# Second attention's output product and last MLP of a two-layer vision tower: a pair's tokens in three full tiles, ten late tokens a pair, MLP groups of 512 columns

## The chip, the cores and the metric

The kernel runs on one core of one Trainium2 chip. The metric is the device time of one execution in microseconds, the median of three runs. TensorE (PE), VectorE (DVE), ScalarE (ACT), GpSimd (POOL) and SyncE (SP) each run their own list of instructions in order and meet through semaphores; SP issues the transfers here. Rows come from one profiled execution; "PEld" is TensorE's loading of the stationary operand.

## The reference

64 images of 3 x 224 x 224 become 196 patches each, and with a class token 197 tokens of 192 numbers. The stream `h` (64 x 197 x 192) then passes four stages, each added to it:

```python
h = _L0_tok_ref(x, ...)                          # patches @ W.T + b, class token, positions
h = h + _L0_attn_ref(_layernorm(h), ...)         # first 64 tokens attend to the rest
h = h + _L0_ffn_ref(_layernorm(h), ...)          # 192 -> 768 -> 192, tanh gelu
h = h + _L1_attn_ref(_layernorm(h), ...)         # 12 heads of 64, softmax over 197, then out @ W_0
h = h + _L1_ffn_ref(_layernorm(h), ...)          # quantised 192 -> 768 -> 192, exact gelu, clip
```

In the second attention `out` (197 x 768 an image) times `W_0` (768 x 192) is the output product. In the last MLP every token is quantised, multiplied with `w1`, passed through gelu, clipped, quantised, multiplied with `w2` and scaled. Every token is on its own in both, so tokens of different images can be processed together.

## The kernel before

Everything stays in SBUF from the patches to the output. `h` has for each image two slots of 128 rows (one token a row): the first holds tokens 0 to 127, the second the 69 others (`ROWS = (128, 69)`). Four stages follow one another: `embed_attend`, `mlp_0`, `attention_1`, `mlp_1`. The change touches the last two.

**attention_1** treats one image a round, in a loop over images (two rounds a turn, the first and last ones written out). Each engine has its own order of steps as a list: `PE_ORDER`, `ACT_ORDER`, `DVE_ORDER`. `x` is the transpose of the normalised tokens, `q0` to `q5` the products that make queries and keys, `v0` to `v3` the values, `s0` to `s5` the scores of two heads each, `t0` to `t5` the transposes of the probabilities, `m0` to `m5` the mixing with the values, `w` the output product. A mark ' means the step is done for the next image, ^ for the one before. In a round TensorE does, around `w`: `s4 w^ t2 s5 q5' v0' t3 m1 v1' v2' s0' t4 x''`. VectorE does `m4 t1 n'' q4' r3 w^ r4 t2 q5' m5`, where `m` is the row maximum of scores, `r` the reciprocal of the sums, `t`, `q`, `v`, `o` the lower halves of the f16 split, and `w` the addition to `h` and the statistics for the next norm. GpSimd multiplies the probabilities of a step by the reciprocals (two operations a step, `p0` to `p5`). SP waits for three query and key products and then issues eight transfers that stack them (`qst`, `kst`), twice an image (`d0`, `d1`); `s0` to `s2` wait for the first eight, `s3` to `s5` for the others.

For `w`, TensorE takes image by image 128 and then 69 tokens as the stationary operand, and for each 6 x 3 matmuls of 192 columns: 36 an image. Whether a tile has 128 or 69 tokens, a matmul streams the 192 columns of `W_0`.

**mlp_1** treats two images (394 tokens) a step, two steps a turn of its loop. TensorE transposes the quantised tokens (8 transposes), makes six chunks of 128 hidden rows by 394 columns (12 matmuls), and from them the output in four token tiles of 128 and 69 rows (8 matmuls of 192 columns each). ScalarE does for each chunk a gelu out of PSUM (L1537) and a rounding copy (L1527), VectorE a clip between them (L1480), and the norm (L1461), rounding (L1467), the clip of the transposed tokens (L1472) and the scaling of the output (`finish`, L1487). GpSimd adds the stream, SP stores two blocks a step (L1511). `finish` of a step waits until the stores of two steps ago are done.

`keep_working` issues matmuls whose result nobody reads; they stand in places where TensorE would wait.

Of the kernel before, what the change touches and what calls it, by code (L numbers as in the profile page):

```python
# [18 lines left out]
F32 = mybir.dt.float32  # L19
# [29 lines left out]
PARTS = ((0, 0), (0, 1), (1, 0))  # L49
EMBED_CHOICES = (96, 144, 192)  # L50
# [3 lines left out]
def build(nc, A, out):  # L54

    n_img = A["x"].shape[0]
    with ExitStack() as ctx:
        def sb(name, shape, dt=F32):
# [9 lines left out]
            "mean_a1": sb("mean_a1", [P, 1]),  # L68
            "mean_a2": sb("mean_a2", [P, 1]),
# [992 lines left out]
def attention_1(nc, S, n_img):  # L1062
# [48 lines left out]
    with ExitStack() as ctx:  # L1111
        sb, ps, sem = stage_tools(nc, ctx)
        xn = sb("b_xn", [P, 2, 2 * P])
        xt = sb("b_xt", [P, 3, SEQ], F16)
# [10 lines left out]
        nmx = [sb(f"b_nmx{r}", [P, 2, 2]) for r in range(2)]  # L1125
        rsum = [sb(f"b_rsum{r}", [P, 2, 2]) for r in range(2)]
        rinv = [sb(f"b_rinv{r}", [P, 2, 2]) for r in range(2)]
# [12 lines left out]
             "b_ot_split", "b_filled", "b_x_ready", "b_q_ready", "b_v_ready", "b_w_ready", "b_h_updated"))  # L1140
        norm_v, norm_s = norm_tables(nc, sb, sem, S, "n2")

# [32 lines left out]
        with nc.Block() as block:  # L1175
            @block.tensor
            def _(pe):
# [3 lines left out]
                last_steps = {("t", 3): 8, ("t", 4): 6, ("t", 5): 3, ("w", 0): 6}  # L1181
# [4 lines left out]
                def step(s, kind, n, img, like, odd):  # L1186
# [6 lines left out]
                    if isinstance(img, int) and img == n_img - 1 and (kind, n) in last_steps:  # L1193
                        if kind == "t":
                            pe.wait_ge(h_updated, img)
                        work(last_steps[kind, n], banks[:, job_bank("w", 0)])
                    if kind == "x":
                        pe.wait_ge(xn_made, img + 1)
                        for c in range(2):
                            x, one = xn[0:ROWS[c], c, :], S["ident"][0:ROWS[c], 0:ROWS[c]]  # L1200
                            t.transpose(out[:, c * P:c * P + ROWS[c]], x[:, 0:P], one)
                            last = t.transpose(out[:, SEQ + c * P:SEQ + c * P + ROWS[c]], x[:, P:2 * P], one)
# [60 lines left out]
                work(9, bank_t[:, 0])  # L1263
# [402 lines left out]
```

## Time and profile before

| | us |
|---|---|
| median of three runs | 2625.82 (2625.82 to 2630.77) |
| span of the profiled execution | 2627.0 |
| TensorE busy | 2499.1 (95%), 27865 matmuls |
| VectorE busy | 2188.3 (83%) |
| ScalarE busy | 2098.1 (80%) |
| GpSimd busy | 1079.7 (41%) |
| output product (L1258), busy | 200.5, 2304 matmuls |
| last MLP: gelu (L1537) and rounding (L1527), busy | 129.7 and 119.1, 192 each |

A line of the timeline gives the start in us, how long it took, engine, line, operation, what is written from what, how many operations are merged into it, and in brackets how long the engine was idle before and who released it. By start times the second attention fills about 787 to 2387 us and the last MLP 2387 to 2627 us. A stretch's row gives the busy time and count of each engine, the granted clock of TensorE (1.00 is 2.4 GHz, 0.50 is 1.2 GHz), the mean busy share of the 16 DMA engines, and what they moved.

### The profile page before, as it was taken

How to read it: one execution, taken by the hardware profiler on the slowest of the kernel's cores; microseconds unless marked ns; L12 is line 12 of the kernel's file. 1: busy time of each engine (PE TensorE's matmuls, PEld its weight loads, DVE VectorE, ACT ScalarE, POOL GpSimd, SP SyncE). 2: the span in 40 equal slices, each digit the busy share in tenths (PEclk: the TensorE clock that was granted, in tenths of full speed). 3: DMA queues.
4: the chain of work that ended last, by engine and by line, in shares of the span. 5: the costliest groups of instructions: out<-in, count | busy, mean ns of one | idle time of the engine just before them, and what ended most of it. 6: DMA issues, size and time to landing. Idle time of an engine off the chain costs nothing. (4 is left out here: it accounts for less than half of the span.)

```text
span 2627.0 us, 83621 instructions
## 1 busy us (share of the span) xinstructions
PE 2499.1 (95%) x27865; PEld 2135.4 (81%) x27865; DVE 2188.3 (83%) x5770; ACT 2098.1 (80%) x6210; POOL 1079.7 (41%) x1501
## 2 busy tenths in 40 slices
PE   5899999999998999999999999999999999998786
PEld 5788867888787888888888888888888888886565
DVE  5766668888867888888888888888888888887997
ACT  4777767777756888888888888888888888886998
POOL 5677733333322333333333333333333333342233
PEclk9999999999999999999999999999999999999999
DMA  6334410000003333333333333333333333330111
GB/s 179 105 110 119 117 28 9 0 0 36 9 1 71 74 80 69 73 79 71 73 77 72 73 76 73 73 75 75 73 73 76 73 72 78 73 71 11 46 41 51
DMA packets 181843, 173.27 MB, mean 66 GB/s; under 512 B 19206, under 2 KB 180432, under 8 KB 181520
## 3 DMA queue, kind: packets, MB, share of 16 engines
q1 hardware_dynamic: 181776, 172.44, 27.7%
q8 instruction: 34, 0.56, 0.1%
q14 instruction: 33, 0.27, 0.0%
HBM read 46.49 MB, written 9.68 MB: 21 GB/s over the span
## 5 line engine op out<-in xcount | busy, mean ns | idle before, releaser
L1404 POOL TENSOR_TENSOR b_pr<-b_pr,b_rinv 128x394 f32<-128x394 f32 (+1 forms) x768 | 626.1, 842 | 990.6 <-DVE b_rinv L1362 990.6
L1299 ACT ACTIVATE b_pr<-b_banks,b_nmx 128x197 f32<-128x197 f32 (+1 forms) x1536 | 627.8, 424 | 37.4 <-DVE b_nmx L1356 28.9
L1356 DVE TENSOR_REDUCE b_nmx<-b_banks 128x2 f32<-128x394 f32 (+1 forms) x768 | 395.8, 557 | 63.2 <-PE b_banks L1224 59.4
L1208 PE MATMUL b_banks<-b_xt,wqkv 128*128 128x197 f16 x3840 | 383.1, 249 | 3.7 <-DVE b_qk L1346 2.4
L1208 PEld LDWEIGHTS b_banks<-b_xt,wqkv 128*128 128x128 f16 x3840 | 317.0, 98 | 35.2 <-issue 18.9
L1234 PE MATMUL b_bank_t<-ident,b_pr 128*128 128x128 f32 (+3 forms) x3072 | 333.8, 250 | 2.8 <-DVE b_pt L1327 2.7
L1224 PE MATMUL b_banks<-b_kst,b_qst 128*128 128x197 f16 (+1 forms) x3072 | 327.3, 249 | 1.6 <-ACT b_pr L1299 1.6
L1299 ACT ACTIVATION_READ_ACCUMULATOR b_pr<-b_banks,b_nmx 128x1 f32 (+1 forms) x1536 | 314.2, 205 | 0.0
L1234 PEld LDWEIGHTS b_bank_t<-ident,b_pr 128*128 128x128 f32 (+3 forms) x3072 | 287.7, 141 | 22.5 <-issue 8.4
L1224 PEld LDWEIGHTS b_banks<-b_kst,b_qst 128*128 128x128 f16 (+1 forms) x3072 | 265.4, 105 | 20.9 <-issue 11.0
L1346 DVE SCALAR_TENSOR_TENSOR b_qk<-b_banks,b_qk 128x394 f16<-128x394 f32 x384 | 216.3, 563 | 56.7 <-ACT b_qk L1284 56.7
L463 PE MATMUL tokens<-tok_w,parts 128*128 128x192 f16 (+1 forms) x2304 | 211.7, 254 | 49.5 <-POOL parts L322 49.5
L1284 ACT ACTIVATE b_qk<-b_banks 128x394 f16<-128x394 f32 x384 | 192.8, 503 | 74.4 <-PE b_banks L1208 72.1
L463 PEld LDWEIGHTS tokens<-tok_w,parts 128*128 128x128 f16 (+1 forms) x2304 | 198.1, 109 | 59.6 <-POOL parts L322 39.7
L1215 PE MATMUL b_banks<-wqkv,b_xt 128*128 128x384 f16 (+1 forms) x1280 | 242.8, 329 | 0.7 <-DVE b_qk L1346 0.4
L954 POOL TENSOR_TENSOR h<-h,fp_bias 69x192 f32 (+3 forms) x128 | 133.5, 1071 | 266.7 <-DVE m_xn L123 266.7
L1270 ACT ACTIVATE b_pt<-b_bank_t 128x394 f16<-128x394 f32 (+1 forms) x384 | 168.9, 494 | 55.0 <-PE b_bank_t L1234 54.2
L322 POOL TENSOR_TENSOR parts<-patches,parts 128x394 f16<-128x394 f32 x192 | 178.6, 959 | 53.7 <-ACT parts L365 53.6
L1258 PE MATMUL b_banks<-wo,b_ot 128*128 128x192 f16 (+1 forms) x2304 | 200.5, 246 | 0.1
L1054 PE MATMUL m_bank_y<-fp,m_hid 128*128 128x192 f16 (+1 forms) x2304 | 195.4, 246 | 1.3 <-DVE h L932 1.3
L1327 DVE TENSOR_TENSOR b_pt<-b_bank_t,b_pt 128x394 f16<-128x394 f32 (+1 forms) x384 | 195.5, 549 | 0.4 <-ACT b_pt L1270 0.4
L1258 PEld LDWEIGHTS b_banks<-wo,b_ot 128*128 128x128 f16 (+1 forms) x2304 | 192.0, 105 | 0.5 <-DVE b_ot L1327 0.5
(244 smaller groups left out, 4904.7 us busy)
## 6 DMA issues: line engine op xcount, KB each, us to landing
b_qst<-b_qk SPq DMA_DIRECT2D x512, 147.8 KB, 2.6
b_kst<-b_qk SPq DMA_DIRECT2D x512, 73.9 KB, 2.3
patches<-in_x SPq DMA_DIRECT2D x64, 588.0 KB, 4.3
out<-z_res SPq DMA_DIRECT2D x32, 192.0 KB
out<-z_res SPq DMA_DIRECT2D x32, 103.5 KB
m_raw_weights<-in_wqkv SPq DMA_DIRECT2D x2, 1152.0 KB, 6.9
m_raw_weights<-in_w SPq DMA_DIRECT2D x2, 576.0 KB, 5.3
h<-in_fc SPq DMA_DIRECT2D x1, 768.0 KB, 5.9
```

The lines of the kernel that those rows point to most:

```text
L463: last = t.matmul(tokens[m][0:ROWS[c], c * D:(c + 1) * D], parts[m][:, pa, k, COLS[c]], tok_w[:, pb, k, :], start=(k == 0 and n == 0), sto ...
L1054: last = t.matmul(bank_y[m][0:ROWS[c], c * D:(c + 1) * D], hid[b][:, pa, f, lo:lo + ROWS[c]], S["fp"][:, pb, f, :], start=(f == 0 and j == ...
L1208: last = t.matmul(out[:, g * SEQ:(g + 1) * SEQ], w[:, (2 * n + g) * P:(2 * n + g + 1) * P], x, start=(j == 0), stop=(j == 4))
L1215: last = t.matmul(out[0:ROWS[c], 0:VH], x[:, COLS[c]], w[:, col:col + VH], start=(j == 0), stop=(j == 4))
L1224: last = t.matmul(banks[0:ROWS[c], c, e * SEQ:(e + 1) * SEQ], qst[:, part, e, n, COLS[c]], kst[:, e, n, :], start=(part == 0), stop=(part ...
L1234: last = t.transpose(bank_t[0:ROWS[kc], kc, e * SEQ + c * P:e * SEQ + c * P + ROWS[c]], pr[n % 3][0:ROWS[c], c, e, COLS[kc]], S["ident"][0 ...
L1258: last = t.matmul(out[0:ROWS[c], c * D:(c + 1) * D], ot[:, pa, f, COLS[c]], S["wo"][:, pb, f, :], start=(f == 0 and j == 0), stop=(f == PA ...
L1299: last = nc.scalar.activation(pr[n % 3][0:ROWS[c], c, e, :], banks[0:ROWS[c], c, e * SEQ:(e + 1) * SEQ], ACT.Exp, bias=nmx[n % 2][0:ROWS[c ...
L1327: return v.tensor_tensor(dst, src, high, ALU.subtract)
L1346: v.scalar_tensor_tensor(out=qk[:, 1, :, n], in0=banks[:, k, 0:2 * SEQ].rearrange("p (g t) -> p g t", g=2), scalar=QK_SCALE, in1=qk[:, 0, ...
L1356: v.reduce_max(nmx[n % 2][0:ROWS[c], c, :], banks[0:ROWS[c], c, 0:2 * SEQ].rearrange("p (e t) -> p e t", e=2), AX.X, negate=True).then_inc ...
L1404: last = nc.gpsimd.tensor_tensor(p, p, inv, ALU.mult)
```

## The change

From the output product on, two images (a pair, 394 tokens) are held in three tiles of 128 and ten late tokens: tile 0 is tokens 0 to 127 of the even image; tile 1 its other 69 and tokens 128 to 186 (59) of the odd one; tile 2 tokens 0 to 127 of the odd one; the late tokens are the odd one's last ten. The late tokens of twelve (or eight) pairs make one more tile: 120, 120 and 80 rows.

- At the start of `attention_1`, behind image 0's transfers, SP issues for each of 32 pairs two SBUF to SBUF copies: 59 rows of `h` into the free rows of the even image's second slot, and ten rows into `hl` (which lies in the projection weights, no longer used). VectorE waits for all of them before `w` of image 0.
- The attention itself runs as before, but an odd image has its tail columns first; `ot` holds both images of a pair side by side, so `w` of an even image takes one tile (18 matmuls), `w` of an odd image two (36). VectorE adds one tile and makes one statistics for an even image, two each for an odd one.
- GpSimd copies for each odd image the late tokens' columns of `ot` away (`k^`, after `p3`). In the last round ScalarE gathers them (`gather_left`, two there and one after it), and TensorE makes three more products of 18 matmuls (`mix_left`), in place of 8 and 6 filler matmuls, and at the very end before 3 filler matmuls (nine before).
- `mlp_1` is written out with no loop: 24 groups of four full tiles (512 columns) and one of the late tiles (320 columns), which is the thirteenth. A store goes out for each piece of a tile: 128, 69, 59 or 10 rows; the group of late tokens has 32 of them.
- Small tiles (`xn`, `xt`, `nmx`, `rsum`, `rinv`) lie in parts of weight tiles that are no longer used.

```diff
+FIRST = P - TAIL
+REST = TAIL - FIRST
+LEFT_PAIRS = P // REST
...
-        ot = sb("b_ot", [P, 2, PAIRS, SEQ], F16)
+        ot = sb("b_ot", [P, 2, PAIRS, 2 * SEQ], F16)
...
-                last_steps = {("t", 3): 8, ("t", 4): 6, ("t", 5): 3, ("w", 0): 6}
+                last_steps = {("t", 5): 3, ("w", 0): 6}
+                last_left = {("t", 3): 0, ("t", 4): 1}
+
+                def mix_left(m, out):
+                    for f in range(PAIRS):
+                        for j, (pa, pb) in enumerate(PARTS):
+                            last = t.matmul(out, gathered[:, pa * PAIRS + f, left_columns(m)], S["wo"][:, pb, f, :], start=(f == 0 and j == 0), stop=(f == PAIRS - 1 and j == 2))
+                    last.then_inc(left_ready, 1)
...
                         pe.wait_ge(ot_split, 3 * (img + 1))
-                        for c in range(2):
+                        for m, lo in enumerate((P, 2 * SEQ - P) if odd else (0,)):
                             for f in range(PAIRS):
                                 for j, (pa, pb) in enumerate(PARTS):
-                                    last = t.matmul(out[0:ROWS[c], c * D:(c + 1) * D], ot[:, pa, f, COLS[c]], S["wo"][:, pb, f, :],
+                                    last = t.matmul(out[:, m * D:(m + 1) * D], ot[:, pa, f, lo:lo + P], S["wo"][:, pb, f, :],
                                                     start=(f == 0 and j == 0), stop=(f == PAIRS - 1 and j == 2))
                         last.then_inc(job_made, 1)
 
                 run(pe, PE_ORDER, step)
-                work(9, bank_t[:, 0])
+                pe.wait_ge(pt_split, PAIRS * n_img)
+                pe.wait_ge(left_gathered, 3)
+                mix_left(2, bank_t[0:rows_left[2], 0, 0:D])
+                work(3, bank_t[:, 1])
...
+                def gather_left(m):
+                    at, pairs = left_columns(m), range(n_img // 2)[m * LEFT_PAIRS:(m + 1) * LEFT_PAIRS]
...
+                    copy(gathered[:, :, at].rearrange("p k (i t) -> p k i t", t=REST),
+                         ol[:, 2 * pairs[0] + 1:2 * pairs[-1] + 2:2, :].rearrange("p i (k t) -> p k i t", t=REST)).then_inc(left_gathered, 1)
...
                     elif kind == "w":
+                        if isinstance(img, int) and img == 0:
+                            dve.wait_ge(moved, 16 * MOVES)
...
                         dve.wait_ge(*made(s, img))
-                        for c in range(2):
-                            last = v.tensor_tensor(h[0:ROWS[c], img, c, :], banks[0:ROWS[c], k, c * D:(c + 1) * D], h[0:ROWS[c], img, c, :], ALU.add)
+                        tiles = ((img - 1, 1), (img, 0)) if odd else ((img, 0),)
+                        for m, (i, c) in enumerate(tiles):
+                            last = v.tensor_tensor(h[:, i, c, :], banks[:, k, m * D:(m + 1) * D], h[:, i, c, :], ALU.add)
...
                             sp.dma_start(kst[rows, e, pairs, :], qk[head, half, 1, pairs, :]).then_inc(stacked[a], 16)
+                    if isinstance(img, int) and img == 0 and a == 1:
+                        for p in range(n_img // 2):
+                            m, row = divmod(p, LEFT_PAIRS)
+                            sp.dma_start(h[TAIL:P, 2 * p, 1, :], h[0:FIRST, 2 * p + 1, 1, :]).then_inc(moved, 16)
+                            sp.dma_start(hl[row * REST:(row + 1) * REST, m, :], h[FIRST:TAIL, 2 * p + 1, 1, :]).then_inc(moved, 16)
...
+                    if kind == "k":
+                        if odd:
...
+                            pool.wait_ge(ot_split, 3 * (img + 1))
+                            nc.gpsimd.tensor_copy(ol[:, img, :].rearrange("p (k t) -> p k t", t=REST),
+                                                  ot[:, :, :, 2 * P:2 * P + REST].rearrange("p a f t -> p (a f) t")).then_inc(left_taken, 2)
...
-                run(pool, [f"p{n}" for n in range(PAIRS)], step)
+                run(pool, "p0 p1 p2 p3 k^ p4 p5".split(), step)
...
-    turns = n_img // 4
-    PAIR = 2 * SEQ
+    GROUP = 4
+    WIDE = GROUP * P
+    tiles = [(p, k) for p in range(n_img // 2) for k in range(3)]
+    groups = [tiles[k:k + GROUP] for k in range(0, len(tiles), GROUP)]
+    groups.insert(len(groups) // 2, [("left", k) for k in range(len(rows_left))])
...
+                def store(g):
+                    b = g % 2
+                    sp.wait_ge(h_done, g + 1)
+                    for k, tile in enumerate(groups[g]):
+                        for i, lo, hi, row in pieces(tile):
+                            sp.dma_start(out[i, lo:hi, :], res[b][row:row + hi - lo, k, :]).then_inc(stored[b], 16)
```

## Rows read from the trace of the kernel before

**Rows 1.** Busy time of each engine in two stretches (columns as told above)

```profile
1200.00:1600.00 400.00, 400.00 (x4697) 351.49 (x4696) 353.25 (x864) 339.09 (x1207) 159.75 (x196) 1.00 0.34 74
2440.00:2600.00 160.00, 127.82 (x1218) 98.12 (x1219) 148.75 (x352) 154.64 (x282) 50.29 (x47) 0.99 0.14 44
```

**Rows 2.** Timeline of TensorE in a middle round: `w`, `t2`, `t3`, next `w`

```profile
1509.60 3.13 PE L1258 MATMUL b_banks<-wo,b_ot 128*128 128x192 f16 x36
1512.57 0.86 PE L1234 MATMUL b_bank_t<-ident,b_pr 128*128 128x128 f32 x8
...
1515.62 0.86 PE L1234 MATMUL b_bank_t<-ident,b_pr 128*128 128x128 f32 x8
...
1534.23 3.13 PE L1258 MATMUL b_banks<-wo,b_ot 128*128 128x192 f16 x36
```

**Rows 3.** Timeline of VectorE in the same round: `m4`, `t1`, `w`, `t2`

```profile
1509.46 1.04 DVE L1356 TENSOR_REDUCE b_nmx<-b_banks 128x2 f32<-128x394 f32 x2 [0.84 <-PE b_banks L1224]
1510.42 1.03 DVE L1327 TENSOR_TENSOR b_pt<-b_bank_t,b_pt 128x394 f16<-128x394 f32 x2
...
1512.96 0.59 DVE L1375 TENSOR_TENSOR h<-b_banks,h 128x192 f32 x2
...
1514.32 1.01 DVE L1327 TENSOR_TENSOR fc<-b_bank_t,fc 128x394 f16<-128x394 f32 x2
```

**Rows 4.** Timeline of GpSimd in the same round: `p3` and `p4`

```profile
1513.12 3.25 POOL L1404 TENSOR_TENSOR b_pr<-b_pr,b_rinv 128x394 f32<-128x394 f32 x4 [4.65 <-DVE b_rinv L1362]
```

**Rows 5.** SP's stacking transfers: image 0's last, image 1's first eight; their landing

```profile
809.35 0.61 SPq L1393 DMA_DIRECT2D b_kst<-b_qk  x1
818.40 0.61 SPq L1392 DMA_DIRECT2D b_qst<-b_qk  x1
...
823.03 0.60 SPq L1393 DMA_DIRECT2D b_kst<-b_qk  x1
...
b_qst<-b_qk SPq DMA_DIRECT2D x512, 147.8 KB, 2.6
```

**Rows 6.** Stretches: a 128-row store, the 69-row store behind it, stacking transfers

```profile
2417.70:2418.10 0.40, 0.40 (x5) 0.24 (x3) 0.40 (x2) 0.40 (x1) 0.00 (x0) 1.00 0.95 321
2419.20:2420.00 0.80, 0.52 (x6) 0.41 (x7) 0.80 (x4) 0.80 (x3) 0.00 (x0) 1.00 0.19 60
...
820.00:824.00 4.00, 2.24 (x21) 1.94 (x20) 3.04 (x9) 3.57 (x16) 0.18 (x1) 0.90 0.77 173
```

**Rows 7.** Timeline of TensorE in round 0: transposes after a wait; `s0` of image 1

```profile
823.09 1.49 PE L1234 MATMUL b_bank_t<-ident,b_pr 128*128 128x128 f32 x8 [1.76 <-DVE b_pt L1327]
...
830.87 0.84 PE L1224 MATMUL b_banks<-b_kst,b_qst 128*128 128x197 f16 x8
```

**Rows 8.** Last MLP: ScalarE's timeline, the chain's steps; ScalarE's copies by size

```profile
2500.11 0.67 ACT L1537 ACTIVATE z_act<-z_bank_h,q_bias,q_scale 128x394 f32<-128x394 f32 x1
...
2501.19 0.67 ACT L1537 ACTIVATE z_act<-z_bank_h,q_bias,q_scale 128x394 f32<-128x394 f32 x1
...
2561.22 1.02 PE z_bank_h L1576 x6
...
2574.76 1.02 PE z_bank_h L1576 x6
...
L365 ACT ACTIVATE parts<-patches 128x1182 f16<-128x1182 f32 x64 | 76.2, 1191 | 96.2 <-PE tokens L463 95.8 <-DMA patches<-in_x 0.2
...
L365 ACT ACTIVATE xs<-xn 128x384 f16<-128x384 f32 x64 | 29.7, 516 | 0.0
```

**Rows 9.** Last `w` and statistics of the attention; first and last stores' issue

```profile
2382.76 3.15 PE L1258 MATMUL b_banks<-wo,b_ot 128*128 128x192 f16 x36
...
2386.59 0.62 DVE L1379 BATCH_NORM_STATS2 stats<-h 128x6 f32<-128x192 f32 x2
...
2416.62 0.80 SPq L1511 DMA_DIRECT2D out<-z_res  x2
...
2622.69 0.84 SPq L1511 DMA_DIRECT2D out<-z_res  x2
```

More of the change, by code:

```diff
@@ new lines, in mlp_1, with rows, column, tokens @@
+    assert all(len(g) == GROUP for g in groups) and len(rows_left) < GROUP
+    groups.insert(len(groups) // 2, [("left", k) for k in range(len(rows_left))])
+    count = len(groups)
+    def rows(tile):
+        return rows_left[tile[1]] if tile[0] == "left" else P
+    def column(tile):
+        return 4 * tile[1] + 3 if tile[0] == "left" else 4 * tile[0] + tile[1]
+    def tokens(tile):
+        if tile[0] == "left":
+            return hl[0:rows(tile), tile[1], :]
+        return h[:, 2 * tile[0] + tile[1] // 2, tile[1] % 2, :]
@@ new lines, in starts, with halves, pieces @@
+    def starts(g):
+        return [sum(map(rows, groups[g][0:k])) for k in range(len(groups[g]) + 1)]
+    def halves(g):
+        n = len(groups[g])
+        return [(lo, min(lo + 2, n), rows(groups[g][lo])) for lo in range(0, n, 2)]
+    def pieces(tile):
+        if tile[0] == "left":
+            pairs = range(n_img // 2)[tile[1] * LEFT_PAIRS:(tile[1] + 1) * LEFT_PAIRS]
+            return [(2 * p + 1, SEQ - REST, SEQ, k * REST) for k, p in enumerate(pairs)]
+        p, k = tile
+        if k == 1:
+            return [(2 * p, P, SEQ, 0), (2 * p + 1, P, P + FIRST, TAIL)]
+        return [(2 * p + k // 2, 0, P, 0)]
@@ L1434, in mlp_1, with in_turn @@
         norm_v, norm_s = norm_tables(nc, sb, sem, S, "n3")
-        def image(u, b, m):
-            return 4 * u + 2 * b + m
-        def chunks_before(u, b):
-            return (2 * u + b) * HC
         LAG = 2
         LOW_BITS = int(np.array(BASE, np.float16).view(np.uint16))
+        def in_turn(order):
+            for g in range(-max(ahead for _, ahead in order), count - min(ahead for _, ahead in order)):
+                for fn, ahead in order:
+                    if 0 <= g + ahead < count:
+                        fn(g + ahead)
@@ L1505, in _ @@
+                in_turn([(add_stream, 0)])
             @block.sync
             def _(sp):
-                def store(u, b):
-                    sp.wait_ge(h_done[b], u + 1)
-                    i = image(u, b, 0)
-                    for c in range(2):
-                        sp.dma_start(out[bass.ds(i, 2), c * P:c * P + ROWS[c], :].rearrange("m t d -> t m d"),
-                                     res[b][0:ROWS[c], :, c, :]).then_inc(stored[b], 16)
-                pipeline(sp, turns, [(store, 0)])
@@ L1515, in _ @@
-                for b in range(2):
-                    sp.wait_ge(stored[b], 32 * turns)
+                def store(g):
+                    b = g % 2
+                    sp.wait_ge(h_done, g + 1)
+                    for k, tile in enumerate(groups[g]):
+                        for i, lo, hi, row in pieces(tile):
+                            sp.dma_start(out[i, lo:hi, :], res[b][row:row + hi - lo, k, :]).then_inc(stored[b], 16)
+                in_turn([(store, 0)])
+                for g in (count - 2, count - 1):
+                    sp.wait_ge(stored[g % 2], stores(g))
@@ L1545, in _ @@
+                in_turn([(gelu, 1)])
                 for f in range(HC - LAG, HC):
[L1546 removed]
+                    round_chunk(count - 1, f)
             @block.tensor
@@ L1593, in _, with down @@
-                pipeline(pe, turns, [(up, 1), (turn_x, 2), (down, 0)])
+                def down(g):
+                    pe.wait_ge(hid_done, HC * g + HC)
+                    if g:
+                        pe.wait_ge(scaled, g)
+                    for m, tile in enumerate(groups[g]):
+                        lo, r = starts(g)[m], rows(tile)
+                        y = bank_y[0:r, m // 2, (m % 2) * D:(m % 2 + 1) * D]
+                        t.matmul(y, S["base"][:, 0:r], S["q2_sum"][:], start=True, stop=False)
+                        for f in range(HC):
+                            t.matmul(y, low_half[g % 2][:, f, lo:lo + r], S["q2"][:, f, :], start=False, stop=False)
+                        last = t.matmul(y, S["picked"][:, 0:r], S["bias_rows"][:], start=False, stop=True)
+                    last.then_inc(made_y, 1)
```

274 lines of the change are left out of this document (153 added, 121 removed).

## The prediction

> **What bounds the kernel now.** I read the busy times by stretch first. From 1200 to 1600 us, inside the second attention, TensorE is busy 400.00 of 400 us at full clock, VectorE 353.25 and ScalarE 339.09; from 2440 to 2600 us, in the last MLP, ScalarE is busy 154.64 of 160 [rows 1]. So a matmul taken out of the attention can shorten it, and a ScalarE instruction taken out of the last MLP can shorten that. The timeline of TensorE then gives the attention's period: the output product `w` starts at 1509.60 and again at 1534.23, so 24.63 us an image [rows 2]. It tells in which order the matmuls run but not how long they would have had to wait without `w`; for that the timelines of VectorE and GpSimd beside it are needed [rows 3, 4].
>
> **Part 1, the output product.** `w` takes 2.97 us for 36 matmuls up to the next group [rows 2], 0.0825 each. A pair now needs 54 instead of 72, all 18 fewer in the even image's `w`: 1.485 us a pair, 47.5 us for 32 pairs, if TensorE stays last everywhere. I think it doesn't. In the round with the short `w`, `t2` could start at 1509.60 + 1.485 = 1511.09, but it needs VectorE's `t1` split, which ends at 1510.42 + 1.03 = 1511.45, so it starts near 1511.5 [rows 3]. VectorE runs without a pause from 1509.46 (`m4`, released by `s4`) to its `w` additions at 1512.96, and `t2`'s split starts at 1514.32 [rows 3]. In these 1.36 us stand two additions, two statistics, their wait and a reciprocal; the change takes one addition and one statistics out of an even image, which I put at 0.25 each (two additions together take 0.59), 0.5 together. `t2`'s split then runs from 1513.8 to 1514.83, and `t3` on TensorE, which waits for it and for GpSimd's third product (two of the four operations that start at 1513.12 and take 3.25, so ready at 1514.75 [rows 4]), starts near 1514.87 and not at 1515.62 [rows 2]. That is 0.75 us gained, not 1.485. What follows moves with it. In sum 32 x 0.75 = **24 us**; the bound above is 47.5, the one below 16 (the VectorE edit alone, 0.5 a pair).
>
> **Part 2, the moves.** The 64 new copies stand on SP's queue right behind image 0's sixteen stacking transfers, whose last is issued at 809.35, and ahead of image 1's first, now issued at 818.40 [rows 5]. Nothing on the compute engines waits for the copies themselves until `w` of image 0; but image 1's `s0` waits for image 1's stacking, which is queued behind them. TensorE wants `s0` at 830.87 [rows 7], and it is in order, so everything behind `s0` waits too.
>
> Two things may be last. *Issue*: SP issues stacking transfers (also SBUF to SBUF) at a pitch of (823.03 - 818.40)/7 = 0.66 us, 64 of them 42 us: from 810 to 852, eight transfers of image 1 to 857, landing 2.6 us later [rows 5] at 859.5. TensorE would stand 28.6 us. *Data*: the store of 128 rows runs at a DMA share of 0.95 and 321 GB/s, the one of 69 rows behind it at 0.19 and 60 GB/s [rows 6]. 0.19 of 16 engines is 3: the 69 rows are carried by three engines, 20 GB/s each, the 128 rows by all sixteen. 3 is the largest divisor of 69 up to 16, as 16 is of 128. A copy of 59 rows, a prime, would by this pattern be carried by **one** engine. The Trainium skill, "DMA: Bandwidth & Descriptors", section "Why a DMA increments its semaphore by 16 and not by 1", says just this: the number of engines is the largest k up to 16 that divides both sides' slowest dimension, and they are the lowest-numbered ones; the trace agrees at 69 rows, and nothing in it has 59. One 59-row copy is 45.3 KB, 2.27 us at 20 GB/s, and with its share of the 10-row copy (one row, 0.04 us) 2.3 us; 32 of them are 73.8 us on the same engine, if it is always the same one. Image 1's stacking is cut over all sixteen, this one too, in order behind the copies: 811 + 73.8 = 884.8, plus its own eight transfers (issued at 818.40 to 823.6, they keep the engines at 0.77 of those 5.2 us, 4.0 us of data [rows 5, 6]), so `s0` starts near 888.8 and TensorE stands 57.9 us. I take this, as the 69-row row is the only one with rows of this size and a row count that sixteen doesn't divide. From below it is bounded by the issue case (28.6), and by 7 us if an issue costs 0.31 (the store pair's second half may be that short); from above by the 14 B/ns (173 GB/s over 0.77 of 16) that an engine reaches in the stacking transfers [rows 6]: 3.2 us a copy, 105 us in all, 89 us of standing. After the stop the clock is at 1.2 GHz for a while: after the wait before 823.09 eight transposes took 1.49 us against 0.86 [rows 2, 7], and some three such groups give 1.7 us. **Moves: +59.6 us.**
>
> **Part 3, the end of the attention.** ScalarE gets two gathers of 1440 elements in the last image's round and one of 960 after it. At 0.846 us per 1000 elements ((1191 - 516)/(1182 - 384) [rows 8]) plus some 0.2 that is 1.4 us each, ahead of `o2` and of `t1`; the last image has waits to take part of it: I book +1.3. The two mixes of 18 matmuls (1.5 us each) replace 14 filler matmuls. The third mix comes after the last `w` (2382.76 + 3.15 [rows 9]); its gather has long ended by then: + 1.5 for the mix, + 0.3 for its addition and statistics beyond the ones now ending at 2387.21 [rows 9], less the overlap with those: +1.2. Together **+2.5** (0 to 5). GpSimd's copy of the late tokens, one in two images, comes between its third and fourth product; the fourth (ready at 1513.12 + 3.25 = 1516.37 [rows 4]) is needed on TensorE only for `t4`, four groups after `t3`, and the copy has 120 elements: nothing. Nor do the loads with permuted columns cost anything.
>
> **Part 4, the last MLP.** A chunk costs ScalarE 2501.19 - 2500.11 = 1.08 us of pitch, a group of six 6.48; in the chain of work two pairs take 2574.76 - 2561.22 = 13.54 us, 6.77 a pair [rows 8], so 0.29 a pair are waits for TensorE. 118 more columns add 0.10 us to each of 12 operations: 7.68 a group. The waits shrink, as ScalarE gives TensorE 0.9 us more for nearly the same 32 + 8 matmuls and transposes and 12 wider ones; I take 7.75 (7.68 to 7.97). 24 x 7.75 + 5.95 for the group of 320 columns (6.48 - 12 x 0.063 + 0.2) = 192 against 32 x 6.77 = 216.6: **-24** (-19 to -27). VectorE has 6.0 us of work in 7.75 and stays below.
>
> Stores: two issues take 0.80 us at 2416.62 [rows 9]. The last group has five instead of two, +1.2 of issue, and its 59-row piece sits on one engine: 106 rows against 62 on the busiest engine, 1.7 us. **+1.9** at the end, which now comes 2627.0 - 2623.5 = 3.5 us after the last issue [rows 9]. The group of late tokens has 32 stores of 10 rows, 12.8 us of issue in a queue whose groups come every 7.75; VectorE's `finish` two groups on waits for them: **+1.5** (0 to 3).
>
> **Sum**: 2627.0 - 24 - 24 + 59.6 + 2.5 + 1.9 + 1.5 = 2644.5 for the profiled execution; the span stands 1.2 above the median of 2625.82, so 2643.3 us.
>
> **Rivals.** *A, the forecast*: one engine carries the 59-row copies and VectorE caps part 1: 2643, with its own bounds (20 to 24 B/ns, 24 to 35 us in part 1, MLP -27 to -19) from 2630 to 2660. 0.56. *B, the copies are bound by issue alone* (59 rows spread over more engines after all): 29 us less, 2614; for it speaks that no 59-row copy is in the trace. 0.14. *C, the copies are hidden* (short issues, spread): 50 us less, 2593. 0.09. *D, the slower side of A*: copies at 14 B/ns: 31 us more, 2674. 0.11. *E, TensorE keeps all its 1.485 us* with the one-engine copies, because VectorE's work can be earlier than I read: 23 us less, 2620. 0.10, half of it within 0.2%. B, C and E end on the other side; the point from which it turns is a standing of TensorE of 40 us, which the copies reach at (871 - 4 - 811)/32 = 1.75 us each on their engine.
>
> **Chances.** About 0.2%, 5.3 us, is what a measurement of this kernel can tell from no change. Slower by more: A above 2631 and D, 0.66. Within: A's lowest end and half of E, 0.07. Faster: B, C and the rest of E, 0.27. The range takes in A, B and E and the near part of D and leaves out C and D's end: 2611 to 2670. The forecast case alone has 2630 to 2660.
>
> **What would show it.** Right: in the profile after, SP issues the 64 copies from about 810 on, the DMA share lies near 1/16 for some 40 us or more behind them, TensorE has one wait of about 58 us before a scores group (released by the stacking transfers) near 831, and the period over two images is 48.5 us and not 49.3 or 47.8. The last MLP's ScalarE pitch is 1.28 us and a group takes 7.75. Wrong: a share near 1 during the copies (B or C), a pair's period of 47.8 (E), a wait on VectorE's `finish` longer than 3 us in the middle of the last MLP.

## The result, and the profile after

The changed kernel takes 2641.55 us (2636.49 to 2642.89), the one before 2625.82 (2623.73 to 2630.77): a ratio of 1.0053, 95% interval 1.0039 to 1.0068, so 0.5% slower. The span of its profiled execution is 2641.0 us, 14.0 more than before.

TensorE and SP around image 1's first scores, timelines of the kernel after (to set beside [rows 5, 7]):

```profile
833.02 1.82 PE L1262 MATMUL b_banks<-wqkv,fp 128*69 128x384 f16 x10
882.66 1.50 PE L1271 MATMUL b_banks<-b_kst,b_qst 128*128 128x197 f16 x8 [47.82 <-DMA b_kst<-b_qk]
```

```profile
813.80 0.72 SPq L1475 DMA_DIRECT2D h<-h  x1
814.56 0.83 SPq L1476 DMA_DIRECT2D pw<-h  x1
...
873.33 0.62 SPq L1475 DMA_DIRECT2D h<-h  x1
873.99 1.31 SPq L1476 DMA_DIRECT2D pw<-h  x1
875.55 0.70 SPq L1470 DMA_DIRECT2D b_qst<-b_qk  x1
```

TensorE stands for 47.82 us before `s0` of image 1, released by the stacking transfers. SP issues the 64 copies from 813.80 to 875.55, 1.93 us a pair. An issue of a late copy takes 0.74 us at the start and up to 1.4 later on: SP itself is held up by what is in front of it, and image 1's stacking is issued only at 875.55.

Stretches of the kernel after (columns as ahead of the prediction): while only copies run; inside the attention; in the last MLP (the last two answer to [rows 1]):

```profile
838.00:848.00 10.00, 0.00 (x0) 0.00 (x0) 0.00 (x0) 0.00 (x0) 0.00 (x0) 0.53 0.08 27
...
1200.00:1600.00 400.00, 396.43 (x4625) 343.60 (x4624) 353.50 (x861) 344.97 (x1227) 164.36 (x208) 1.00 0.34 74
...
2440.00:2600.00 160.00, 131.12 (x1058) 91.61 (x1057) 128.49 (x304) 155.80 (x247) 47.08 (x40) 0.95 0.16 48
```

During the copies the DMA share is 0.08, that is 1.3 engines of 16, at 27 GB/s. In the attention TensorE is no longer busy throughout: 3.6 us of 400 are waits.

TensorE's timeline from a long `w` (36 matmuls, odd image) over the short one (18) to the next, and VectorE in the short round (against [rows 2, 3]):

```profile
1504.52 3.13 PE L1305 MATMUL b_banks<-wo,b_ot 128*128 128x192 f16 x36
...
1529.14 1.65 PE L1305 MATMUL b_banks<-wo,b_ot 128*128 128x192 f16 x18
1531.13 0.89 PE L1281 MATMUL b_bank_t<-ident,b_pr 128*128 128x128 f32 x8 [0.35 <-DVE fp L1391]
...
1534.49 0.88 PE L1281 MATMUL b_bank_t<-ident,b_pr 128*128 128x128 f32 x8
...
1552.95 3.13 PE L1305 MATMUL b_banks<-wo,b_ot 128*128 128x192 f16 x36
```

```profile
1529.96 1.03 DVE L1391 TENSOR_TENSOR fp<-b_bank_t,fp 128x394 f16<-128x394 f32 x2
...
1532.49 0.32 DVE L1445 TENSOR_TENSOR h<-b_banks,h 128x192 f32 x1
1532.98 0.36 DVE L1449 BATCH_NORM_STATS2 stats<-h  x1 [0.17 <-DVE h L1445]
...
1533.34 1.01 DVE L1391 TENSOR_TENSOR b_pt<-b_bank_t,b_pt 128x394 f16<-128x394 f32 x2
```

A pair takes 48.43 us. Before, three `w` in a row start at 1509.60, 1534.23 and 1558.73, which is 49.13. The round with the long `w` is as long as it was (24.62); the one with the short `w` has fallen from 24.50 to 23.81. `t2` waits for `t1`'s split, as expected; `t3` starts 5.35 us after the short `w`, 6.02 after the long one.

ScalarE in the last MLP, the last statistics of the attention, and GpSimd's last addition in the kernel after (against [rows 8, 9]):

```profile
2503.23 0.81 ACT L1672 ACTIVATE z_act<-z_bank_h,q_bias,q_scale 128x512 f32<-128x512 f32 x1
...
2504.50 0.82 ACT L1672 ACTIVATE z_act<-z_bank_h,q_bias,q_scale 128x512 f32<-128x512 f32 x1
```

```profile
2414.84 3.14 PE L1305 MATMUL b_banks<-wo,b_ot 128*128 128x192 f16 x36
...
2419.89 0.36 DVE L1456 BATCH_NORM_STATS2 stats<-pw 80x6 f32<-80x192 f32 x1
...
2630.00 1.94 POOL L1635 TENSOR_TENSOR z_res<-h,z_res 128x384 f32<-128x384 f32 x2 [2.05 <-DVE z_res L1617]
```

The 14.0 us can be laid out by marks that both timelines have:

| stretch | before | after | difference |
|---|---|---|---|
| start to first stacking transfer | 799.56 | 803.32 | +3.8 |
| from there to `w` of image 0 | 46.78 | 96.24 | +49.5 |
| `w` of image 0 to `w` of image 61 | 1498.57 | 1476.84 | -21.7 |
| to the last statistics' end | 42.30 | 43.85 | +1.6 |
| last MLP | 239.8 | 220.7 | -19.0 |

The first line isn't the change's. In profiles of later kernels with the same code up to there (58 rows, 53 rows and 14 transfers, below), the first stacking transfer is issued at 799.60, 799.41 and 797.31; a stage without change differs by some us from one execution to the next.

### The profile page after: what moved, and what is told of

Same layout as the page of the kernel before. It is cut to its first block and busy times, and to the rows that moved or that the text cites. A ratio compares the mean times of both kernels' runs of the same rounds, so it can differ in the third digit from the quotient of the medians.

```text
span 2641.0 us, 80520 instructions
## 1 busy us (share of the span) xinstructions
PE 2450.3 (93%) x26949; PEld 2063.4 (78%) x26949; DVE 2125.3 (80%) x5606; ACT 2082.5 (79%) x6129; POOL 1076.9 (41%) x1519
## 5 line engine op out<-in xcount | busy, mean ns | idle before, releaser
L1495 POOL TENSOR_TENSOR b_pr<-b_pr,fc 128x394 f32<-128x394 f32 (+1 forms) x768 | 626.2, 841 | 1012.6 <-DVE fc L1426 1012.6
L1349 ACT ACTIVATE b_pr<-b_banks,fc 128x197 f32<-128x197 f32 (+1 forms) x1536 | 626.1, 422 | 35.0 <-DVE fc L1420 27.7
L1420 DVE TENSOR_REDUCE fc<-b_banks 128x2 f32<-128x394 f32 (+1 forms) x768 | 395.9, 556 | 111.2 <-PE b_banks L1271 107.2
L1255 PE MATMUL b_banks<-fp,wqkv 128*128 128x197 f16 x3840 | 384.1, 249 | 3.7 <-DVE b_qk L1410 2.4
L1255 PEld LDWEIGHTS b_banks<-fp,wqkv 128*128 128x128 f16 x3840 | 315.2, 98 | 36.9 <-issue 19.1
L1349 ACT ACTIVATION_READ_ACCUMULATOR b_pr<-b_banks,fc 128x1 f32 (+1 forms) x1536 | 311.9, 203 | 0.0
L1262 PE MATMUL b_banks<-wqkv,fp 128*128 128x384 f16 (+1 forms) x1280 | 243.8, 329 | 0.6 <-DVE b_qk L1410 0.4
L1320 ACT ACTIVATE b_pt<-b_bank_t 128x394 f16<-128x394 f32 (+1 forms) x384 | 168.9, 493 | 79.2 <-PE b_bank_t L1281 73.8
L1069 PEld LDWEIGHTS m_bank_y<-fp,m_hid 128*128 128x128 f16 (+1 forms) x2304 | 190.4, 105 | 1.7 <-issue 1.5
L1391 DVE TENSOR_TENSOR b_val<-b_banks,b_val 128x384 f16<-128x384 f32 (+1 forms) x256 | 141.4, 552 | 61.2 <-ACT b_val L1320 59.1
```

The source lines that it names most:

```text
L1069: last = t.matmul(bank_y[m][0:ROWS[c], c * D:(c + 1) * D], hid[b][:, pa, f, lo:lo + ROWS[c]], S["fp"][:, pb, f, :], start=(f == 0 and j == ...
L1255: last = t.matmul(out[:, g * SEQ:(g + 1) * SEQ], w[:, (2 * n + g) * P:(2 * n + g + 1) * P], x, start=(j == 0), stop=(j == 4))
L1262: last = t.matmul(out[0:ROWS[c], 0:VH], x[:, COLS[c]], w[:, col:col + VH], start=(j == 0), stop=(j == 4))
L1349: last = nc.scalar.activation(pr[n % 3][0:ROWS[c], c, e, :], banks[0:ROWS[c], c, e * SEQ:(e + 1) * SEQ], ACT.Exp, bias=nmx[n % 2][0:ROWS[c ...
L1391: return v.tensor_tensor(dst, src, high, ALU.subtract)
L1420: v.reduce_max(nmx[n % 2][0:ROWS[c], c, :], banks[0:ROWS[c], c, 0:2 * SEQ].rearrange("p (e t) -> p e t", e=2), AX.X, negate=True).then_inc ...
```

## The experiments

All of them compute the same output as the kernel before; the one called moves_only has copies added to it whose result nobody reads.

**One engine, or the issue?** The first two kernels keep the number of copies, and nearly all of their rows, and change only the row count: from 59 to 58, and from 59 to 53. The rows left over go in one more transfer behind the 64.

```diff
-sp.dma_start(h[TAIL:P, 2 * p, 1, :], h[0:FIRST, 2 * p + 1, 1, :]).then_inc(moved, 16)
+sp.dma_start(h[TAIL:TAIL + 58, 2 * p, 1, :], h[0:58, 2 * p + 1, 1, :]).then_inc(moved, 16)
...
+sp.dma_start(h[TAIL + 58:P, 0::2, 1, :], h[58:FIRST, 1::2, 1, :]).then_inc(moved, 16)
```

> The changed kernel with each 59-row copy cut to 58 rows (2 x 29); the 59th row of all 32 pairs follows in one transfer of 32 rows. 65 transfers in place of 64, 98% of the rows in transfers like before. Theory (a row count that is prime puts the whole copy on one DMA engine, 32 ns a row: 1.93 us a pair): 58 rows lie on two engines, 0.93 us a pair, and what is left is SP's issue at 0.62 + 0.74 a pair, 43.5 us in all. TensorE's wait before s0 of image 1 falls from 47.8 to about 30, time 2641.5 - 18 = 2624. Rival 1 (the rate is that of the bytes or of the queue, whatever the row count): nothing changes, wait 47, 2641. Rival 2 (issue was the bound all along): nothing changes either, 2642.

> The changed kernel with each 59-row copy cut to 53 rows (prime as well); the six rows left over of all 32 pairs follow in one transfer. Theory (one engine, 32 ns a row): 54 rows a pair on that engine instead of 60, 1.74 us instead of 1.93, 6.2 us less in all, 1 us back for the added transfer: wait 43, time 2636. Rival (issue): as many issues as before and one more, wait 48.5, time 2642. Beside the 58-row kernel: more rows there, yet that one should be the faster by 12 us by the theory, and equal or slower by the rivals.

Measured: with 58 rows 2624.05 us (2621.29 to 2626.86, ratio 0.9991, 0.9982 to 1.0001), with 53 rows 2636.46 (2634.1 to 2639.4, ratio 1.0039, 1.0027 to 1.005). TensorE's wait and the stretch of ten microseconds, first with 58 rows, then with 53:

```profile
864.50 1.50 PE L1271 MATMUL b_banks<-b_kst,b_qst 128*128 128x197 f16 x8 [33.43 <-DMA b_kst<-b_qk]
```

```profile
838.00:848.00 10.00, 0.00 (x0) 0.00 (x0) 0.00 (x0) 0.00 (x0) 0.00 (x0) 0.50 0.12 36
```

```profile
875.38 1.50 PE L1271 MATMUL b_banks<-b_kst,b_qst 128*128 128x197 f16 x8 [45.94 <-DMA b_kst<-b_qk]
```

```profile
838.00:848.00 10.00, 0.00 (x0) 0.00 (x0) 0.00 (x0) 0.00 (x0) 0.00 (x0) 0.50 0.09 27
```

By the medians one row less in each copy is worth 17.5 us and six rows less 5. Part of that, 2 to 3 us of each, goes with the late first stages of the changed kernel, which no row count touches: from the first stacking transfer to `s0` of image 1 it takes 79.3 us (803.32 to 882.66) with 59 rows, 64.9 (799.60 to 864.50) with 58 and 76.0 (799.41 to 875.38) with 53, so one row less is worth 14.4 us and six rows less 3.4. With 58 rows SP is never held: a late copy's issue takes 0.74 us, late in the row as well, the 65 transfers go out in 47.4 us (810.06 to 857.41), and more bytes a second move than with 53 rows (36 against 27 GB/s). With 53 rows the copies take 55.0 us (809.90 to 864.94), 1.72 a pair for 54 rows; with 59 it was 1.93 for 60. Both are 32 ns a row of 768 bytes on one engine. That is the theory's price and neither rival's: both rivals had 58 rows no faster than 59. What is left at 58 rows is the issue. The waits were 3 us longer than expected in both, and that the times still came within a microsecond is luck: the first stages were 3.7 and 3.9 us shorter than in the changed kernel's profile and made up for it.

**Fewer and larger transfers.** The same rows in 14 transfers:

```diff
+for lo, hi in ((0, 48), (48, FIRST)):
+    sp.dma_start(h[TAIL + lo:TAIL + hi, 0::2, 1, :], h[lo:hi, 1::2, 1, :]).then_inc(moved, 16)
+for row in range(LEFT_PAIRS):
+    n = len(range(row, n_img // 2, LEFT_PAIRS))
+    sp.dma_start(hl[row * REST:(row + 1) * REST, 0:n, :],
+                 h[FIRST:TAIL, 2 * row + 1::2 * LEFT_PAIRS, 1, :]).then_inc(moved, 16)
```

> The changed kernel with 14 transfers instead of 64 for the same rows: 48 rows of all 32 pairs in one, the other 11 rows of all pairs in a second, and the ten late rows of two or three pairs each in twelve more. Theory: 16 x 3 rows and 11 rows spread over many engines, 14 issues of 0.7 take 10 us, and image 1's stacking is not late any more: TensorE's wait of 47.8 and the 1.7 us at the lower clock go, time 2641.5 - 49.5 = 2592, which is below the kernel before (2625.8) by the 24 + 21 - 2.5 us that the other parts give, less the 3.8 us by which the first two stages took longer in the profile after. Rival: if the 1920 row transfers cost 32 ns each wherever they run, or the queue takes so many of them no faster, the wait stays 40 or more: 2635. Second rival: the wait goes, but the gain is taken back by a later wait that it hid; then the attention's first images show it: 2600 to 2620.

Measured: 2597.63 us (2593.98 to 2598.66), ratio 0.9891 (0.9874 to 0.9908). The expected 2592 was 5 us too low, since a wait remains. TensorE and SP:

```profile
834.51 1.50 PE L1271 MATMUL b_banks<-b_kst,b_qst 128*128 128x197 f16 x8 [7.17 <-DMA b_kst<-b_qk]
```

```profile
807.76 2.81 SPq L1474 DMA_DIRECT2D h<-h  x2
810.61 16.63 SPq L1477 DMA_DIRECT2D pw<-h  x12
827.49 0.69 SPq L1470 DMA_DIRECT2D b_qst<-b_qk  x1
```

The twelve late-row transfers take SP 1.39 us each instead of the 0.7 I had put: the likely cause is the 1152 KB in front of them, which the engines must first carry. `s0` still waits for stacking behind the moves.

**The same transfers where SP is idle.** SP has nothing to do between the start of the attention and image 0's stacking.

> The 14 transfers of the grouped kernel, put where SP has nothing to do: the two large ones and six of the late rows' at the very start of the second attention, some 12 us before image 0's first stacking transfer, the other six behind image 0's stacking. Theory (what TensorE waits for is image 1's stacking behind the moves on SP's queue): the wait of 7.2 us and the 1.7 at the lower clock that the grouped kernel still has go, 2597.6 - 8.9 = 2589. Rival (image 0's stacking is now late instead, since the moves take more than the 12 us of idle time): the wait only changes its place, 2593 to 2598.

Measured: 2586.81 us (2583.63 to 2595.28), ratio 0.9854 (0.9829 to 0.9879). SP's timeline:

```profile
785.79 2.84 SPq L1470 DMA_DIRECT2D h<-h  x2
788.68 11.25 SPq L1466 DMA_DIRECT2D pw<-h  x6
799.97 0.69 SPq L1480 DMA_DIRECT2D b_qst<-b_qk  x1
...
810.71 4.93 SPq L1466 DMA_DIRECT2D pw<-h  x6
818.59 0.67 SPq L1480 DMA_DIRECT2D b_qst<-b_qk  x1
```

SP is held here too (1.9 us a transfer in the first six), but it is done by 799.93, just in time, and TensorE's wait before `s0` is gone from the trace. The moves cost nothing at this place. The kernel before and this one start the attention's first matmul at 785.64 and 785.84 and come to `w` of image 0 60.70 and 60.69 us later. This kernel beats the kernel before and the changed one.

**The moves alone.** The kernel before with the 64 copies of the change and VectorE's wait for them, nothing else.

> The kernel before with nothing but the 64 copies of the change, at the same place of SP's queue and to the same rows (free there), and VectorE's wait for them before w of image 0; nobody uses what they write. Theory: their cost by itself is the wait of 47.8 and 1.7 us at the lower clock: 2626 + 49.5 = 2675. Rival (part of the wait in the changed kernel came from elsewhere, as from its first two stages): less than +45. The difference to the changed kernel, 2675 - 2641.5 = 34, is then what its other parts bring together.

Measured: 2675.52 us (2674.22 to 2677.93) beside 2626.11 (2622.9 to 2630.92) for the kernel before, measured with it, ratio 1.019 (1.0173 to 1.0207). The copies cost 49.4 us by themselves:

```profile
876.59 1.50 PE L1226 MATMUL b_banks<-b_kst,b_qst 128*128 128x197 f16 x8 [49.50 <-DMA b_kst<-b_qk]
```

What the other parts bring is 39.3 by the kernel before against the early one, and 39.1 by the table (21.7 + 19.0 - 1.6). By the medians of this kernel and the changed one it is 34.0, 5 less; in their profiles the changed kernel issues its first stacking transfer 6.3 us later (803.32 against 797.05), ahead of the copies in both.

**Is the last MLP's gain its width?** The early kernel with `GROUP = 3`, 384 columns.

> The early kernel with the last MLP in groups of three tiles (384 columns) in place of four (512): 32 groups and the late one, 33 x 12 ScalarE instructions where there are 25 x 12. Theory of part 4 (the last MLP lasts as long as ScalarE's instructions, each a fixed part plus its columns): the pitch is 1.07 instead of 1.275, 32 x 6 x 1.07 + 6 = 211 and up to 0.2 a group of waits for TensorE, against 24 x 7.65 + 6 = 190: +21 to +27, 2610 to 2616. Rival (the gain of the last MLP came from its being written out without a loop, not from the width): +0 to +5, 2589 to 2594.

Measured: 2611.92 us (2611.4 to 2616.1), ratio 0.9949 (0.9932 to 0.9966): 25.1 more than the early kernel. ScalarE's pitch is the expected one:

```profile
2479.43 0.67 ACT L1679 ACTIVATE z_act<-z_bank_h,q_bias,q_scale 128x384 f32<-128x384 f32 x1
...
2480.49 0.67 ACT L1679 ACTIVATE z_act<-z_bank_h,q_bias,q_scale 128x384 f32<-128x384 f32 x1
```

1.06 us for 384 columns, 1.275 for 512 and 1.08 for 394: a chunk has a part that doesn't depend on its width, and a quarter of the chunks fewer saves it. The pitch accounts for 20 of the 25 us (192 x 1.06 against 144 x 1.275); the others go with longer waits of ScalarE for TensorE, 7.1 us of 2440 to 2560 against 3.3 in the early kernel, at a granted clock of 0.89 from 2440 to 2600 (0.97 from 2440 to 2560 in the early one). At this width, written out without a loop as well, the gain of the last MLP is gone.

**Is VectorE the cap in part 1?** The first try moves the next norm `n''` from behind `t1` to behind `t2`.

```diff
-"m2 q1' r1 t0 q2' r2 m3 o2^ q3' m4 t1 n'' q4' r3 "
-"w^ r4 t2 q5' m5 v0'").split()
+"m2 q1' r1 t0 q2' r2 m3 o2^ q3' m4 t1 q4' r3 "
+"w^ r4 t2 n'' q5' m5 v0'").split()
```

> The early kernel with VectorE's next norm n'' behind t2 instead of ahead of q4'. Part 1 said that TensorE can't keep all of the 1.485 us a pair since VectorE's work ahead of t3 ends too late; in the profile after, t3 starts at 1534.49 and the TensorE group ahead of it ends at 1534.24. Theory: t3 then starts as soon as TensorE is free, 0.25 us a pair, and the 0.35 before t2 (it waits for t1's split, untouched) stays: period of a pair 48.43 - 0.25 = 48.2, 8 us less, 2581. Rival 1 (GpSimd's third product is as late as VectorE's split): r3 moves forward by 1.0 us with it, so this gives no other time. Rival 2 (x'' or s0' now waits for the norm): the pair gets longer, 2592 or more. Rival 3 (the cap was something else): 2589, same as the early kernel.

Measured: 2642.5 us (2640.12 to 2643.34), ratio 1.0059 (1.0042 to 1.0076). That is 56 us more than the early kernel, on the side of the second rival, and for a reason that none of them named. VectorE and GpSimd of this kernel:

```profile
1550.73 0.94 DVE L136 TENSOR_SCALAR fc<-h,mean,rstd 128x128 f32 x1
1551.60 0.93 DVE L138 TENSOR_SCALAR fc<-h,mean,rstd 128x128 f32 x1
1552.45 0.33 DVE L136 TENSOR_SCALAR fc<-h,mean,rstd 69x128 f32 x1
```

```profile
1549.09 3.35 POOL L1502 TENSOR_TENSOR b_pr<-b_pr,fc 128x394 f32<-128x394 f32 x4 [3.54 <-DVE fc L1426]
```

A norm instruction that took 0.33 us takes 0.94 while GpSimd multiplies, and 0.33 again from the moment GpSimd is done (1549.09 + 3.35 = 1552.44). Before and after the change alike, VectorE does the norm in a gap in which GpSimd waits for `r3`. To test this as the cause, the next kernel leaves the norm where it was and moves only `r3`, a reciprocal (0.17 us in the trace), ahead of it, so that GpSimd starts sooner:

```diff
-m3 o2^ q3' m4 t1 n'' q4' r3 "
+m3 o2^ q3' m4 t1 r3 n'' q4' "
```

> The early kernel with one reciprocal of VectorE (r3, 0.1 us) moved from behind q4' to ahead of the norm n'', nothing else. It releases GpSimd's third product 1.5 us sooner, so that GpSimd's four multiplications now run beside the norm. Theory (the norm's instructions with the 128 x 128 f32 rows in SBUF take 0.94 instead of 0.33 us beside a multiplication of GpSimd, which is what made the kernel with the norm behind t2 slower by 56 us): the norm takes 1.2 us more ahead of t2, t3 is later in both rounds, in all 1.5 to 1.8 us a pair, 48 to 58 us: 2635 to 2645. Rival (that kernel was slower for the order, since the next rounds' products waited for what the norm had displaced): the products come sooner here and nothing is displaced, so 2587 or a little less.

Measured: 2647.12 us (2642.86 to 2650.47), ratio 1.0075 (1.0058 to 1.0091), 60 more than the early kernel:

```profile
1502.21 0.31 DVE L136 TENSOR_SCALAR fc<-h,mean,rstd 128x128 f32 x1
1502.44 0.86 DVE L138 TENSOR_SCALAR fc<-h,mean,rstd 128x128 f32 x1
1503.23 0.88 DVE L136 TENSOR_SCALAR fc<-h,mean,rstd 69x128 f32 x1
```

```profile
1502.37 1.66 POOL L1502 TENSOR_TENSOR b_pr<-b_pr,fc 128x394 f32<-128x394 f32 x2 [3.07 <-DVE fc L1426]
```

The first norm instruction, begun before GpSimd, is as short as ever; the next two, begun beside it, are slowed; the fourth, after it, is not. So the collision is shown in two orders, and in this one it costs the 60 us without any displaced product. How much of the first order's 56 us it made is not shown: there the norm, slowed to 2.3 us, also stands ahead of `q5'`, and TensorE waits for the splits behind it, and no run has that order without the collision. The Trainium skill, "SBUF — State Buffer", section "Who interferes with whom", says that a `tensor_scalar` can run in a mode that takes the port pair VectorE shares with GpSimd, that whoever is first holds it for a whole instruction, and that the other is blocked, not slowed in proportion. The trace agrees: 0.31 when first, 0.86 to 0.94 when behind, the last slowed instruction ends 0.08 and 0.09 us after GpSimd does (1504.11 against 1504.03, 1552.53 against 1552.44), and GpSimd's two multiplications are almost unchanged (1.66 against 1.64 in the early kernel).

The second try at the cap moves the statistics of `w`'s rows instead, behind `t2`, with the addition left where it was.

> The early kernel with the statistics of w's rows taken out of VectorE's step w and put behind t2 (the addition stays ahead of it). Where the norm was moved before, a norm instruction ran at 0.94 instead of 0.33 us while GpSimd worked; a statistic reads one operand and took 0.25 to 0.28 wherever it stood. Theory (part 1's cap is what VectorE has ahead of t3): one statistic and the 0.17 us for which it waits go from ahead of t2 in the even image's round, so t3 starts when TensorE is free, 0.25 us a pair sooner: period 48.43 - 0.25 = 48.2, 8 us less than the early kernel, 2587 - 8 = 2579. Rival 1 (the cap lies elsewhere): no change, 2587. Rival 2 (a statistic beside GpSimd's products is slowed as the norm was): 0.6 us more on VectorE behind t2, which delays q5' and m5; slower, 2595 or more.

Measured: 2585.84 us (2582.28 to 2586.54), ratio 0.9838 (0.9825 to 0.9852), beside the early kernel's 0.9854 (0.9829 to 0.9879): less than these runs can tell apart. TensorE's timeline can:

```profile
1499.96 3.13 PE L1305 MATMUL b_banks<-wo,b_ot 128*128 128x192 f16 x36
...
1524.59 1.65 PE L1305 MATMUL b_banks<-wo,b_ot 128*128 128x192 f16 x18
1526.58 0.89 PE L1281 MATMUL b_bank_t<-ident,b_pr 128*128 128x128 f32 x8 [0.35 <-DVE fp L1391]
...
1529.80 0.91 PE L1281 MATMUL b_bank_t<-ident,b_pr 128*128 128x128 f32 x8
...
1548.29 3.13 PE L1305 MATMUL b_banks<-wo,b_ot 128*128 128x192 f16 x36
```

A pair takes 48.33 instead of 48.43, 3 us in all and not 8; `t3` starts 5.21 us after the short `w` instead of 5.35. VectorE ahead of `t3` was part of the cap, but only 0.1 to 0.14 of it. What is last now is GpSimd:

```profile
1528.11 3.24 POOL L1504 TENSOR_TENSOR b_pr<-b_pr,fc 128x394 f32<-128x394 f32 x4 [4.58 <-DVE fc L1426]
```

```profile
1528.27 1.01 DVE L1391 TENSOR_TENSOR b_pt<-b_bank_t,b_pt 128x394 f16<-128x394 f32 x2
```

VectorE's split for `t3` ends at 1529.28; GpSimd's third product, the first two of its four operations, near 1529.73; `t3` starts at 1529.80, and the trace names GpSimd as what releases it. In the early kernel the two end at 1529.77 and near 1529.69, so there the split is the later by a little. The statistic isn't slowed beside GpSimd (0.35 us at 1529.20).

**The end.** Both kernels build on the one with the late statistics. In the first, each group's smaller stores go ahead of its 128-row ones; in the second the stores are ordered wholly by size, smallest first, and the 69- and 59-row stores of the last two pairs are cut at multiples of sixteen.

> The kernel before this one in the list, with the stores of each group of the last MLP sorted: the pieces of 59 and 69 rows are issued ahead of the 128-row ones. In the profile of the early kernel the end comes 7.3 us after GpSimd's last addition. Theory (a 59-row store is carried by one engine at 32 ns a row, 1.9 us, and a 69-row one by three): issued first, they run beside the issue of the others, and 1 to 1.9 us of the 7.3 go, 2577.5. Rival (the last issue and its landing set the end, whatever piece it is): no change, 2579.

> The kernel with early moves, late statistics and sorted stores; besides, the 69-row and 59-row stores of the last two pairs are cut at multiples of sixteen rows (64 + 5 and 48 + 11). In the profile of the one without the cut, the last 3.6 us of the span show a DMA share of one engine at 23 GB/s. Theory (that is a 59-row store on its one engine, with the 59-row piece of the pair before it in front): with the cut no engine has more than 4 rows of a piece, two more issues at 0.40 us each come in, and the end comes some 2.5 to 3.5 us sooner: 2582.7 - 2.5 = 2580. Rival (SP's issue of the last stores is what ends last): 0.8 us later, 2583.5.

Measured: 2582.69 us (2580.08 to 2591.52), ratio 0.9838 (0.9821 to 0.9856), for the sorted stores; 2581.66 (2580.89 to 2583.95), ratio 0.9833 (0.9819 to 0.9847), with the cut. By time none of the three (late statistics, sorted, cut) can be told from the next. In the profile GpSimd's last addition is 9.2 us ahead of the end with the late statistics alone (7.3 in the early kernel, from which the expectation started), 8.5 with the sorted stores and 4.8 with the cut ones:

```profile
GB/s 0 20 45 63 48 43 50 68 33 38 30 28 40 43 184 300 106 45 45 23 25 30 43 86 267 222 129 302 30 23 23 25 23 23 23 23 23 10 0 0
```

```profile
GB/s 31 54 97 239 329 319 36 26 21 24 24 2 0 0 0 12 26 78 43 19 47 147 59 250 192 201 64 40 45 43 97 7 144 173 154 277 203 102 0 0
```

These are the DMA rates in 40 slices over the last 12 us (sorted) and the last 13 us (cut). The run of 23 GB/s at the end, 2.7 us long, is the rate of one engine, as the 59-row pieces have it; with the cut it is gone. Sorting alone brought 0.7. The medians differ by 1.0 us where 2.5 were expected; single runs of one kernel lie further apart than that, so how much of the 3.7 us the time keeps stays open.

## Why the prediction was right, and where it was not

The forecast was 2643.3 us for a median of 2641.55, and slower by more than 0.2%; both held, by case A. That they came within 2 us of each other is luck: the terms below were off by up to 10 us and partly made up for each other. In the forecast's order:

| term | predicted | measured | from |
|---|---|---|---|
| output product | -24 | -21.7 to `w` of image 61, some -22.5 in all | timelines |
| moves | +59.6 | +49.5 (profile), +49.4 (alone) | table, moves_only |
| end of the attention | +2.5 | +2.3 | table, with one short `w` (0.7) taken out |
| last MLP, first gelu to last rounding | -24 + 1.5 | -23.8 | 219.6 before, 195.8 after |
| end of the stores | +1.9 | +4.6 | GpSimd's last addition to the end: 4.5 and 9.1 |
| first two stages | 0 | +3.8 | one execution to another |

- **Moves.** The mechanism was the one forecast: one engine carries a copy of 59 rows, SP's queue passes it on to image 1's stacking, and TensorE, in order, stands for all of it. The size was off by 10 us, and the term that was mis-sized is the 20 GB/s an engine, read at 69 rows as the mean of a stretch of 0.8 us [rows 6]. In steps of 0.2 us that stretch reads 42, 58, 69 and 69 GB/s, so up to 23 an engine; what slowed its first half is open. Over 32 copies it was 24, so 1.93 us a copy and not 2.3, and the copies were out after 61.8 us and not 73.8; what follows took 3 us longer than put, since `s0` starts 7.1 us behind the issue of image 1's stacking (875.55 to 882.66) where I had 4.0 behind the copies' data. The rule by which the Trainium skill ("DMA: Bandwidth & Descriptors", section "Why a DMA increments its semaphore by 16 and not by 1") counts the engines now has its own test, and the traces agree: 59 and 53 rows run at one engine's rate, 32 ns a row, and 58 faster (36 against 27 GB/s). Which engine of the sixteen it is, no run here shows.
- **Where the order was not as told.** I had SP issue the copies in 42 us and then image 1's stacking, to wait in the queue. In fact SP was held up by the backlog, and image 1's stacking was issued only at 875.55. With it go the 3 us above.
- **Output product.** `t2` waits 0.35 us for `t1`'s split, as read from [rows 3]: 0.5 of the 1.485 are gone there. A pair gained 0.70 where the forecast said 0.75, so a further 0.28 is gone. It is lost where I had put it, ahead of `t3`: `t3` comes 0.67 us earlier than in the long round (5.35 against 6.02), and the round gains no less. But VectorE's statistics made only 0.10 of it; the rest goes with GpSimd's third product, which the forecast had at nearly the same time as VectorE's split (1514.75 and 1514.83). The trace with the late statistics shows it last; no run moved it alone without the collision. Rival E (all of 1.485) has fallen.
- **End of the attention.** The gathers took 1.40 and 1.42 us against 1.4 expected.
- **Last MLP.** ScalarE's pitch is 1.275 us against 1.28 forecast, and going back to 384 columns costs 25 us, the whole gain. The late tokens' 32 stores cost next to nothing: the following `finish` instructions come 8.4 and 7.85 us after the one before, where 7.66 is usual and 8.6 is seen elsewhere too.
- **End of the stores.** The term was too small by 2.7 us: the five issues took 4.2 us and not 2.0, and the landing came 1.3 later. I take it that SP is held by the backlog of the one engine here too: with the pieces cut, seven issues take 3.1 us, and in the early kernel, whose last two groups come 5.8 us apart and not 4.0, the same five take 2.5. Cutting the pieces takes this back in the profile (4.8 us).
- **The sum.** 14.0 in the profiles, 17.5 predicted: the copies 10 too high, the stores 2.7 and the first stages 3.8 too low. The first stages' part is chance; without it the terms would have been 7 too high. By the medians the change cost 15.7 us.

What could not be told apart by time: the early kernel, its late statistics and its sorted or cut stores, at 2581.7 to 2586.8. All are 1.5 to 1.7% faster than the kernel before.

## What to carry to other kernels

Count a transfer's rows before its bytes: 59 rows and 53 rows, primes above sixteen, each ran on one DMA engine, whose backlog also held the queue that issued it and all that came behind. Cut such a transfer at a multiple of sixteen, put many small ones into one, and place them where the queue is idle. When an order of VectorE looks as if it had slack, look at what GpSimd does in the same microseconds before moving an instruction: a reciprocal of 0.17 us moved ahead by five instructions cost 60 us. A gain that is one engine's (1.485 us a pair) is worth only what the engine beside it lets through (0.70), and the waits in the round around it tell how much.

## What the runs showed of the hardware that I had not expected

- A norm instruction of VectorE (`TENSOR_SCALAR`, 128 x 128 f32 in SBUF) takes 0.33 us alone and 0.86 to 0.94 beside a multiplication of GpSimd that began first; `BATCH_NORM_STATS2` (0.35) isn't affected.
- SP's issue of a transfer is not a fixed cost: 0.74 us for a 10-row copy when the engines keep up, mostly 1.3 to 1.4 behind 59-row copies, 1.39 (mean of twelve) and 1.9 (mean of six) behind a transfer of 1152 KB.
- A row of 768 bytes takes one DMA engine 32 ns, SBUF to SBUF, at 53 and at 59 rows alike; and six rows of the 59 are worth less (3.4 us from the first stacking transfer to `s0`) than the one row that makes the count divisible by two (14.4 us).
